# Directed scores: the transposed cross part added onto the square part in PSUM, and a pre-norm shift moved ahead of a weight split

## The edit

The square part is left in PSUM, with the accumulation flag of the bank set only by the first matmul; one matmul per graph adds the transposed cross part onto it. VectorE then adds the copied cross part to that sum. ScalarE's copy of the square part and its semaphore go. In VectorE's list of a directed step other than step 0, the second pair's pre-norm shift of the next step moves ahead of the low split, the scales and the last projection.

```diff
             def high_scores(t, pair):
...
                         last = pe.matmul(square_bank[pair][:, at:at + 2 * NODES], hT[:, t % HALVES, c, 0, g, :],
-                                         hT[:, t % HALVES, c, :, g, :], start=(c == 0), stop=(c == CHUNKS - 1))
+                                         hT[:, t % HALVES, c, :, g, :], start=(at == 0 and c == 0), stop=(c == CHUNKS - 1), skip_group_check=True)
...
             def add_cross(t):
                 for g in range(GROUP):
                     if g % 2 == 0:
                         pe.wait_ge(cross_ready, t * PAIRS + g // 2 + 1)
-                        pe.wait_ge(square_ready, t * PAIRS + g // 2 + 1)
-                    at = (g % 2 * 2 + 1) * NODES
-                    into = square_bank[g // 2][:, at:at + NODES]
-                    pe.matmul(into, cross[:, g, :], ident_rounded[:, :], start=True, stop=False)
-                    last = pe.matmul(into, ident_rounded[:, :], cross[:, g, :], start=False, stop=True)
+                    at = g % 2 * 2 * NODES
+                    last = pe.matmul(square_bank[g // 2][:, at:at + NODES], cross[:, g, :], ident_rounded[:, :],
+                                     start=False, stop=True, skip_group_check=True)
                 last.then_inc(d_scores_done, 1)
...
                     act.activation(cross[:, two, :], both[:, :, 1, :], ACT.Copy).then_inc(cross_ready, 1)
-                    act.activation(e[:, two, :], both[:, :, 0, :], ACT.Copy).then_inc(square_ready, 1)
...
             def add_scores(t):
-                wait_ahead(dve, waits_passed, (square_ready, t * PAIRS + PAIRS), (d_scores_done, t + 1))
+                wait_ahead(dve, waits_passed, (cross_ready, t * PAIRS + PAIRS), (d_scores_done, t + 1))
                 for g in range(GROUP):
                     at = g % 2 * 2 * NODES
-                    last = dve.tensor_tensor_reduce(e[:, g, :], e[:, g, :], square_bank[g // 2][:, at + NODES:at + 2 * NODES],
+                    last = dve.tensor_tensor_reduce(e[:, g, :], cross[:, g, :].bitcast(F32), square_bank[g // 2][:, at:at + NODES],
                                                     1.0, LOWEST, ALU.add, ALU.max, row_max[:, g:g + 1])
...
                     take_projection(t, 3, matrices=(1,))
+                    if opens:
+                        pre_shift_of(t + 1, 1)
                     for m in lows if t % HALVES else lows[:1]:
                         split_low(t // HALVES + 1, m)
                     find_scales(t)
                     take_projection(t, 3, matrices=(2,))
-                    if opens:
-                        pre_shift_of(t + 1, 1)
```

More of the change, by code:

```diff
@@ L212, in build @@
         proj_in_psum, proj_ready = sem("proj_in_psum"), sem("proj_ready")
-        cross_in_psum, cross_ready, square_ready = sem("cross_in_psum"), sem("cross_ready"), sem("square_ready")
+        cross_in_psum, cross_ready = sem("cross_in_psum"), sem("cross_ready")
         d_scores_done, max_done, neg_max_done, d_exp_done = (
```

## The program it belongs to

```python
u = jnp.einsum('bid,bjd->bij', h, h) / temper
a = jax.nn.softmax(u, axis=-1)
delta = a * adjacency_matrix
attn = delta / (jnp.sum(delta, axis=-1, keepdims=True) + 1e-10)
hl = h @ wl.T + b_l;  hs = h @ ws.T + b_s;  hr = h @ wr.T + b_r
ctx = (attn * upper) @ hl + diag_a[..., None] * hs + (attn * lower) @ hr
o = (ctx - mean) / jnp.sqrt(var + LN_EPS) * g + beta      # then relu
```

## Baseline

| | us |
|---|---|
| median of 3 runs | 394.07 (393.37 to 395.55) |
| profiled execution, its own time | 394.08 |
| its span, slowest core | 392.4 (cores 389.7 to 392.4) |
| TensorE matmul busy | 378.2 (96%) |
| VectorE busy | 303.7 (77%) |
| ScalarE busy | 168.0 (43%) |
| GpSimd busy | 111.6 (28%) |

### Profiler output for the unedited kernel

How to read it: one execution, slowest core, us unless ns; L and a number is a source line. 1 busy time by engine, 2 the same in 40 slices (tenths; PEclk the granted TensorE clock), 3 DMA queues, 4 the chain that set the end, 5 groups by cost and what they waited for, 6 DMA issues and landing times.

```text
span 392.4 us, 6618 instructions; the slowest of 8 cores (389.7 to 392.4 us)
## 1 busy us (share of the span) xinstructions
PE 378.2 (96%) x2264; PEld 334.7 (85%) x2264; DVE 303.7 (77%) x1006; ACT 168.0 (43%) x377; POOL 111.6 (28%) x195
## 2 busy tenths in 40 slices
PE   5999999999999999998999999999999999999995
PEld 4998898898898898995896897897896788888985
DVE  4669899889769688999576997986997855557772
ACT  3333443352450441343465214334234576666660
POOL 3200770851821963923801000000011350000000
PEclk9699999999999999999999999999999999999995
DMA  7999811001003001101000031000000000000101
GB/s 154 266 226 292 218 40 63 0 2 60 1 2 120 2 1 62 60 2 61 3 0 1 2 116 67 0 0 2 0 3 0 2 0 3 21 22 23 41 20 40
DMA packets 9616, 19.55 MB, mean 50 GB/s; under 512 B 1648, under 2 KB 6640, under 8 KB 9456
## 3 DMA queue, kind: packets, MB, share of 16 engines
q1 hardware_dynamic: 9584, 19.14, 17.2%
HBM read 17.57 MB, written 1.57 MB: 49 GB/s over the span
## 4 chain that ended last, share of the span: by engine, by line
PE 85%; DVE 7%; ACT 4%; DMA 1%; issue 1%; POOL 1%; SPq 0%; DVEq 0%
PE bank L115 20%; PE bank L116 19%; PE bank L117 19%; PE bank L625 5%; PE bank L610 4%; PE bank L412 4%; PE bank L411 4%; PE bank L597 3%; PE bank L345 3%; PE bank L383 2%; DMA raw_weights<-in_weights 1%; ACT h L683 1%; DVE hT L892 1%; PE bank L527 1%; ACT hT L688 1%
## 5 line engine op out<-in xcount | busy, mean ns | idle before, releaser
L115 PE MATMUL bank<-weights_high,hT 128*128 128x384 f32 x288 | 101.9, 354 | 4.1 <-DVE hT L892 2.5
L116 PE MATMUL bank<-weights_low,hT 128*128 128x384 f32 x288 | 97.4, 338 | 0.0
L117 PE MATMUL bank<-weights_high,hT 128*128 128x384 f32 x288 | 97.4, 338 | 0.0
L115 PEld LDWEIGHTS bank<-weights_high,hT 128*128 128x128 f32 x288 | 54.9, 191 | 5.9 <-DVE hT L892 2.8
L116 PEld LDWEIGHTS bank<-weights_low,hT 128*128 128x128 f32 x288 | 54.9, 191 | 0.9
L117 PEld LDWEIGHTS bank<-weights_high,hT 128*128 128x128 f32 x288 | 54.8, 190 | 0.0
L912 DVE TENSOR_TENSOR proj<-bank,directed_bias 128x384 f32<-128x384 f32 x72 | 38.9, 551 | 15.7 <-PE bank L117 15.7
L115 PE MATMUL bank<-hT,weights_high 128*128 128x512 f32 x108 | 42.9, 398 | 0.5 <-DVE hT L892 0.4
L116 PE MATMUL bank<-hT,weights_high 128*128 128x512 f32 x108 | 42.1, 390 | 0.0
L117 PE MATMUL bank<-hT,weights_low 128*128 128x512 f32 x108 | 42.1, 389 | 0.0
L825 ACT ACTIVATE scores<-scores,head_max 128x128 f32<-128x128 f32 x96 | 30.0, 390 | 12.0 <-DVE head_max L1210 12.0
(11 more groups left out here) (123 smaller groups left out, 780.2 us busy)
## 6 DMA issues: line engine op xcount, KB each, us to landing
raw_weights<-in_weights SPq DMA_DIRECT2D x17, 576.0 KB, 5.2
out<-features SPq DMA_DIRECT2D x8, 192.0 KB, 1.9
directed_bias<-in_directed_bias SPq DMA_DIRECT2D x1, 1152.0 KB, 17.1
features<-in_x SPq DMA_DIRECT2D x4, 192.0 KB, 3.7
features<-in_x SPq DMA_DIRECT2D x1, 768.0 KB, 11.8
raw_weights<-in_weights SPq DMA_DIRECT2D x3, 192.0 KB, 5.4
directed_bias<-in_directed_bias SPq DMA_DIRECT2D x3, 192.0 KB, 10.7
directed_gamma<-in_directed_gamma SPq DMA_DIRECT2D x1, 576.0 KB, 9.7
```

Of the source, the lines that this page charges most:

```text
L115: pe.matmul(out, left[0], right[0], start=start, stop=False)
L116: pe.matmul(out, left[0], right[1], start=False, stop=False)
L117: return pe.matmul(out, left[1], right[0], start=False, stop=stop)
```

## Forecast, written ahead of the run

The prediction took TensorE to bound the kernel where the change acts: 394.1 us less 2.6 us for 24 removed matmuls and 0.1 us for the moved shift gave 391.4 us, range 389.9 to 393.2 us.

## Measured

The edit saved 0.65% of the run time.

The changed kernel takes 391.52 us (median of nine runs), the kernel before 394.07 us (nine runs in the same rounds): ratio 0.9935, 95% interval 0.9915 to 0.9955, so 1.8 to 3.3 us faster. Left out of all ratios and counts are two runs, one of the nine with the change (427.6 us) and one of the 19 of the kernel before that stood beside the experiments (443.0 us), in which the cores of one die had a granted clock of 0.81 to 0.85.

A forecast was written before the change was run, and what follows sets the result against it.

The forecast's parts named there:

- TensorE's queue for the path: Directed stretch, 42 to 67 us: TensorE busy throughout, so what leaves its queue shortens the span; 2.6 us in all.
- The price of a matmul: Directed layers' scores: each removed matmul is worth 0.11 us, not 0.28; 24 matmuls give 2.6 us.
- I keep the whole saving: Directed steps: VectorE, busy 23.51 of 25.00 us, still has about 1 us left after a step shortens by 0.44 us.
- The moved shift: Last directed step: TensorE's idle 1.53 us ahead of the transposes moves behind transposes and convolutions; 0.1 us gained at most.
- The other side: Three steps: early shift waits up to 0.70 us for the root, VectorE becomes the bound; 396.2 us, slower given 0.05.

The follow-up runs named there:

- the scores part alone: The changed kernel with the pre-norm shift put back in its old place: 391.52 us (four runs), ratio to the kernel before 0.9935.

## Review

### Why the prediction was right, and where one of its terms missed

**The main cause.** The gain is TensorE's issue time of the removed matmuls, one 128x128 matmul per graph and directed step. With the scores part alone the kernel took 391.52 us, as with the whole change (391.52 us). With a matmul per graph, whose result nobody reads, put back beside everything else it took 394.10 us, as the kernel before (ratio 1.0002). The forecast took TensorE's queue for the path, from the window from 42 to 67 us (the end of step 0 and most of step 1), in which it was busy 25.00 of 25.00 us at a granted clock of 1.00, its higher level, 2.4 GHz. That holds for the other directed steps as well: from 14 to 185 us the view of TensorE's waits names one of 1.5 us on every core of the kernel before and, on three cores, one of 0.2 us.

**The total is in part luck.** The forecast was 391.4 us and put its whole 2.7 us into the directed steps. A step is one layer on half of a core's graphs, and the directed layers are steps 0 to 5. "The stretch" is the time on one core from its first scores matmul to its last bilinear context matmul; it took 278.35 us before and 276.2 us after (median of the eight cores), 2.15 us less. The time measured end to end fell by 2.55 us. The forecast had no term for the 0.4 us between the two: with the stretch's 2.15 us alone the time would have been 391.9 us.

**The price of a matmul.** The forecast took 0.11 us, the distance between two starts, and not the 0.28 us that one record shows. That held: the eight matmuls that add the cross parts of four graphs took 0.84 us before, the four of the changed kernel take 0.40 us, and each of steps 0 to 3 is 0.44 to 0.46 us shorter. Priced by their records the 24 matmuls would have been 24 x 0.28 = 6.7 us, which no run shows. The Trainium skill, "TensorE: Matmul & The Clock Gate", section "Back-to-back issue gap", says that in a stream of weight loads and matmuls the spacing is set by both, pipelined, and gives about 81 ns per matmul at 128 columns. The trace does not bear out that figure for these matmuls: each has its own weight load and they start 110 ns apart, and the trace decides.

**The step that missed: "I keep the whole saving".** The forecast looked for a loss in VectorE's average load, 23.51 of 25.00 us in the same window, and took the room there for room in every step. Of the 2.6 us, 2.15 arrived in the stretch. Most of the missing 0.5 us is in one step: step 4 went from 28.42 to 28.38 us, where steps 1 to 3 went from 28.05 to 27.60 us. There GpSimd builds the side masks for the bilinear layers, two products of 2.39 us, and VectorE's scaling of the row maximum, which has both its ends in SBUF, could not finish until the second one had: it ended at 137.36 us, the GpSimd product at 137.33 us. VectorE came earlier by about the saved time, and the scaling took 1.13 us instead of the 0.71 us of the kernel before. In both kernels GpSimd's products with gamma and beta, pushed back by the side masks, then held two masked scores for about 1 us each where others take 0.29 us. So TensorE, which had waited 0.16 us for the last of them, now waited 0.56 us, and the saving of this step was gone. With the side masks moved behind the masked scores, the changed kernel's step 4 took 27.60 us and the kernel before 28.04 us; the stretch took 275.35 and 278.0 us, and the change was worth 278.0 - 275.35 = 2.65 us, its full sum. So the loss was contention between VectorE and GpSimd, at one place, and not load. A held instruction alone cost nothing: in step 1 of the changed kernel the scaling took 0.75 us, ending 0.02 us after a product of GpSimd, and the step still gave its 0.45 us, because TensorE had no wait in it.

The Trainium skill, "SBUF — State Buffer", section "Who interferes with whom", says that a VectorE instruction with two SBUF inputs contends with a GpSimd instruction that reads SBUF, that the scalar form can too in its two-port mode, and that whoever comes second blocks until the first is done. The trace agrees: the scaling ends 0.03 us after the GpSimd product that it meets (0.02 us in the kernel before), and VectorE's reads with one operand in PSUM (0.28 us each) run through the same side-mask product unharmed.

**The moved shift.** The change also moves a small VectorE operation of the next layer's norm (the shift) ahead of longer work. The forecast gave it 0.1 us at most, because the bilinear products wait for VectorE's list to end and the list was only reordered. Right in its mechanism: with the shift alone the ratio was 0.9989 (0.9969 to 1.0009), and the idle 1.53 us ahead of the transposes came back as 1.2 us ahead of a context matmul and 0.5 us ahead of the products. The stretch stayed at 278.3 to 278.4 us: it measured 0, not 0.1.

**The other side.** The fear that the early shift finds the reciprocal root not ready did not come true: in step 5 the root ended at 174.62 + 0.70 = 175.32 us and the shift started at 175.85 us, and in step 1, on another core, at 62.78 and 63.31 us.

**What stays open.** The end-to-end difference of 2.55 us has an interval of 1.8 to 3.3 us, which holds the 2.15 us of the stretch too. But the traces show where more can come from. Behind the stretch, the slowest core of the kernel before and then that of the changed kernel (length, busy TensorE, weight loads, VectorE, ScalarE, GpSimd, mean granted clock, DMA share, GB/s):

```profile
296.70:392.40 95.70, 88.87 (x674) 77.73 (x672) 61.64 (x310) 53.04 (x142) 11.10 (x12) 0.94 0.05 18
```

```profile
296.00:390.30 94.30, 87.50 (x674) 76.36 (x672) 61.61 (x310) 52.99 (x142) 11.07 (x12) 0.96 0.05 18
```

The work is the same, and the clock is not. It falls from 1.00 to 0.50 (1.2 GHz) between 381 and 382 us on the first core, some 11 us ahead of its end, and between 382 and 383 us on the second, some 8 us ahead of it. Ahead of the fall TensorE had a gap in both: it was busy for 0.61 us of the 1 us from 378 us, and for 0.55 us of the 1 us from 377 us. Of the 18 runs of the kernel before that stood beside the experiments, nine have a core whose clock over the whole span is 0.977, and take 394.2 to 396.5 us; the other nine take 392.1 to 393.9 us, median 393.4. None of eight runs with the change has such a core, nor any of four with the scores part alone; with the unread matmuls put back, six of ten have one. So the difference to the nine without it, 393.4 - 391.5 = 1.9 us, is close to the stretch, and the rest seems to go with the clock near the end. Why the kernels with fewer matmuls have no such core is not shown.

### What to carry to other kernels

On an engine whose queue has next to no gap, price a removed instruction by the distance between starts in that place, and then look step by step, not on average, at who releases the next wait. Where a saving on the busy engine does not arrive in one step of several equal ones, look for an instruction of another engine that ends at the same moment as the held one: a one-off job of GpSimd placed where it is idle can sit on VectorE's critical instruction. A reordering that removes an idle time was worth nothing here, as the list that ends last kept its length. And where start and end scatter the total, compare a stretch between two landmarks on every core: it agreed within 0.2 us over the cores, where the interval of the times was 1.5 us wide.

### What the runs showed of the hardware that was not expected

- A VectorE instruction of 4 elements per partition (TENSOR_SCALAR, SBUF to SBUF), 0.17 us at its shortest, took as long as 1.13 us beside a GpSimd product of 2.39 us and ended 0.03 us after it. In the kernel before with the side masks moved it ran in 0.17 us:

```profile
138.27 0.17 DVE L923 TENSOR_SCALAR row_max<-row_max 128x4 f32<-128x4 f32 x1
```

- The hold goes by operands: in the changed kernel's step 4 the add of the scores (cross in SBUF, sum in PSUM) took its usual 0.28 us during the same GpSimd product.

```profile
135.27 0.29 DVE L916 CUSTOM_DVE_ANT_0 e<-cross,bank 128x128 f32<-128x128 f32 x1
...
135.90 0.28 DVE L916 CUSTOM_DVE_ANT_0 e<-cross,bank 128x128 f32<-128x128 f32 x1
```
